# Edges sorted by class before they are ranked, and six instead of four of the eight key units merged to 256

## The diff under test

In `prepare` each edge becomes one 32-bit key (class + 2 in the upper bits, its word below). The keys are compared as floats and sorted on VectorE within each partition, as eight interleaved runs of 1024, in 55 stages that are issued between the steps of the normalisation of x. Dropped edges come last, and edges whose source is past the end come between them and the wanted ones. The farthest kept column and the farthest wanted column, over all partitions, go into registers: the loops that count, rank and scatter run to those instead of to all 8192 columns. The words go to DRAM in one DMA at the end of `prepare`. In `pool_rows`, `MERGED_UNITS` is 6 instead of 4: six of eight units go through the ten layers of `MERGE_PLAN` where they went through the two of `LAST_PLAN`, and the first eight stages of VectorE's merge work on half as many keys.

```diff
+RUNS = 8
+KEY_AT = 1 << 22
+DROPPED = 2 * TILES
+ALL_BELOW = 4.0
+WANTED_BELOW = 2.0 ** -62
+EDGE_STAGES = [(RUNS << n, RUNS << k) for n in range((ECOLS // RUNS).bit_length() - 1) for k in range(n, -1, -1)]
...
-MERGED_UNITS = 4
+MERGED_UNITS = 6
...
+                    t.then(nc.vector.tensor_scalar(code, code, float(DROPPED), 2.0, ALU.min, ALU.add))
+                    t.then(nc.vector.tensor_scalar(code, code, float(KEY_AT), None, ALU.mult))
+                    nc.vector.tensor_tensor(edge_keys_i[1][:, bass.ds(k * ECHUNK, ECHUNK)], code, word,
+                                            ALU.bitwise_or).then_inc(edges_read, 1)
...
+            def edge_stage(s):
+
+                p, k = EDGE_STAGES[s]
+                first = EDGE_STAGES.index((p, p))
+                source, target = edge_keys[(s - 1) % 2], edge_keys[s % 2]
...
+                if 2 * k == p:
+                    from_, to = (v.rearrange("p (n m w) -> p n m w", m=4, w=k)[:, :, 0::3, :]
+                                 for v in (edge_keys[first % 2], edge_keys[(first + 1) % 2]))
+                    nc.vector.tensor_copy(to, from_).then_inc(edge_idle, 1)
+                hi_in, lo_in = compared(source, p, k)
+                hi_out, lo_out = compared(target, p, k)
+                nc.vector.tensor_tensor(lo_out, hi_in, lo_in, ALU.max)
+                nc.vector.tensor_tensor(hi_out, hi_in, lo_in, ALU.min).then_inc(edge_sorted, 1)
...
+            for k in range(2 * N_X):
+                statistics(k)
+                for s in range(k * len(EDGE_STAGES) // (2 * N_X), (k + 1) * len(EDGE_STAGES) // (2 * N_X)):
+                    edge_stage(s)
+                normalise(k)
+
+            t.then(nc.vector.tensor_reduce(least, edge_keys[0].rearrange("p (j r) -> p j r", r=RUNS), AX.X, ALU.min))
+            for n, bound in enumerate((ALL_BELOW, WANTED_BELOW)):
+                last = nc.vector.tensor_scalar(below[:, n, :], least, bound, None, ALU.is_lt)
+            t.then(last)
+            nc.vector.tensor_reduce(reach, below, AX.X, ALU.add).then_inc(reach_ready, 1)
...
+            nc.vector.tensor_scalar(b.rounds_i[0:1, 0:2], b.rounds_i[0:1, 0:2], 5, None, ALU.logical_shift_right)
...
 def rank(nc, b):
...
-            with dve.Fori(0, SUPERS // 2) as i:
+            with dve.Fori(0, rounds) as i:
...
 def pool_rows(nc, b):
...
-            with pool.Fori(0, ECOLS // SCAT // 2) as i:
+            rounds = pool.value_load(b.rounds_i[0:1, 1:2], min_val=1, max_val=ECOLS // SCAT // 2)
+            with pool.Fori(0, rounds) as i:
```

More of the change, by code:

```diff
@@ L507, in build @@
     eps = sb("eps", [P, 3], F32)
+    rounds_i = sb("rounds_i", [P, 4], I32)
     counts = sb("counts", [P, 64], F32)
@@ L544, in build @@
         x2_d, x_t, xnt, xnt_d, y_d)
-    b.hk_d, b.net, b.many, b.last_row = hk_d, net, many, last_row
+    b.hk_d, b.net, b.many, b.last_row, b.rounds_i = hk_d, net, many, last_row, rounds_i
     prepare(nc, b)
@@ L559, in prepare @@
     edge_in = [sem(f"edge_in{s}") for s in range(2)]
-    word_out = [sem(f"word_out{s}") for s in range(2)]
-    words_made, edges_read = sem("words_made"), sem("edges_read")
+    word_out, words_made, edges_read = sem("word_out"), sem("words_made"), sem("edges_read")
+    edge_sorted, edge_idle, reach_ready, reach_turned, rounds_ready, counted = (
+        sem("edge_sorted"), sem("edge_idle"), sem("reach_ready"), sem("reach_turned"), sem("rounds_ready"),
+        sem("edges_counted"))
     hot_ready, hot_used = sem("hot_ready"), sem("hot_used")
@@ L567, in prepare @@
         sem("stats_ready"), sem("std_ready"), sem("normed"), sem("turned"), sem("turned_copied"))
-    dve_step = sem("dve_step_prepare")
+    dve_step, split = sem("dve_step_prepare"), sem("edge_split")
     hi_all = carve(HI_AT, [ECOLS + SUPER], BF16)
@@ L576, in prepare @@
     words = carve(at + 2048, [2, ECHUNK], I32)
+    edge_keys = [carve(14336, [ECOLS]), carve(HI_AT, [ECOLS])]
+    edge_keys_i = [carve(14336, [ECOLS], I32), carve(HI_AT, [ECOLS], I32)]
+    least = carve(HI_AT, [ECOLS // RUNS])
+    below = carve(HI_AT + 1024, [2, ECOLS // RUNS])
+    reach = carve(HI_AT + 3072, [2])
+    reach_f = carve(HI_AT + 3074, [4])
+    part = [carve(0, [2048], I32), carve(2048, [2048], I32)]
     hi4 = carve(at + 3072, [ECHUNK], I32)
@@ L644, in _ @@
             sp.wait_ge(weight_in, 16 * (EXPERTS + 1))
+            sp.wait_ge(words_made, 1)
+            sp.dma_start(b.words_d[:, :], edge_keys_i[0]).then_inc(word_out, 16)
+            sp.wait_ge(word_out, 16)
             for s in range(2):
                 sp.wait_ge(xt_out[s], 32 * N_X)
-                sp.wait_ge(word_out[s], 16 * N_E)
                 sp.wait_ge(x_in[s], 16 * (N_X + 1))
@@ L657, in _ @@
             nc.vector.memset(b.counts[:], 0.0)
-            nc.vector.memset(hi_all[:, ECOLS:], 512.0)
-            nc.vector.memset(low_all[:, ECOLS:], 0.0)
             dve.wait_ge(const_in, 16 * 8)
@@ L678, in _ @@
                     dve.wait_ge(edge_in[s], (i + 1) * 32)
-                    dve.wait_ge(word_out[s], i * 16)
                     dst, src = dst_in[:, s, :], src_in[:, s, :]
+                    word = words[:, s, :]
                     nc.vector.tensor_scalar(lo7, dst, P - 1, None, ALU.bitwise_and)
                     nc.vector.tensor_scalar(hi, dst, 7, None, ALU.logical_shift_right)
-                    t.then(nc.vector.tensor_scalar(words[:, s, :], src, float(TOKENS - 1), 256.0, ALU.min, ALU.mult))
@@ L685, in _ @@
-                    nc.vector.tensor_scalar(low_all[:, bass.ds(k * ECHUNK, ECHUNK)], lo7, 1.0, None, ALU.add)
+                    nc.vector.tensor_scalar(word, src, float(TOKENS - 1), 256.0, ALU.min, ALU.mult)
+                    t.then(nc.vector.tensor_scalar(code, src, float(TOKENS - 1), float(TILES), ALU.is_ge, ALU.mult))
                     nc.vector.tensor_scalar(beyond, hi, float(TILES), 8.0 * TILES, ALU.is_ge, ALU.mult)
-                    t.then(nc.vector.tensor_scalar(code, src, float(TOKENS - 1), float(TILES), ALU.is_ge, ALU.mult))
+                    nc.vector.tensor_tensor(word, word, lo7, ALU.bitwise_or)
@@ L688, in _ @@
                     t.then(nc.vector.tensor_tensor(code, code, hi, ALU.bitwise_or))
[L689 to L708, removed]
+                    t.then(nc.vector.tensor_tensor(code, code, beyond, ALU.max))
+                    t.then(nc.vector.tensor_scalar(code, code, float(DROPPED), 2.0, ALU.min, ALU.add))
+                    t.then(nc.vector.tensor_scalar(code, code, float(KEY_AT), None, ALU.mult))
@@ L709, in _ @@
+                    nc.vector.tensor_tensor(edge_keys_i[1][:, bass.ds(k * ECHUNK, ECHUNK)], code, word,
+                                            ALU.bitwise_or).then_inc(edges_read, 1)
+                    dve.wait_ge(edges_read, k + 1)
             x_base = base + 2 * N_E * STEPS
             X_STEPS = 7
[L711 to L726, removed]
-                    dve.wait_ge(turned, k)
[L729 to L732, removed]
@@ new lines, in edge_stage @@
+            def edge_stage(s):
+                p, k = EDGE_STAGES[s]
+                first = EDGE_STAGES.index((p, p))
+                source, target = edge_keys[(s - 1) % 2], edge_keys[s % 2]
+                if s == 0:
+                    dve.wait_ge(edges_read, 2 * N_E)
+                else:
+                    dve.wait_ge(edge_sorted, s)
+                if s > 2:
+                    dve.wait_ge(edge_idle, sum(q > RUNS and EDGE_STAGES.index((q, q)) + 1 < s
+                                               for q, at_ in EDGE_STAGES if q == at_))
+                if 2 * k == p:
[6 more added lines that the diff above has]
+                nc.vector.tensor_tensor(hi_out, hi_in, lo_in, ALU.min).then_inc(edge_sorted, 1)
@@ new lines, in statistics @@
+            def statistics(k):
+                s = k % 2
+                t = Tally(dve, dve_step, base=k * X_STEPS + x_base)
+                dve.wait_ge(x_in[s], (k // 2 + 1) * 16)
+                for q in range(4):
+                    last = nc.vector.bn_stats(stat[:, q, :], xs[s][:, q, :])
+                t.then(last)
+                dve.sem_inc(b.settled[0], 1)
+                for q in range(4):
+                    last = nc.vector.bn_aggr(mv[:, s, q, :], stat[:, q, :])
+                t.then(last)
+                nc.vector.tensor_scalar(var, mv[:, s, :, 1], LN_C_EPS, None, ALU.add).then_inc(stats_ready, 1)
@@ new lines, in normalise @@
+            def normalise(k):
+                s = k % 2
+                t = Tally(dve, dve_step, base=k * X_STEPS + x_base + 2)
+                dve.wait_ge(std_ready, k + 1)
+                newton(nc, t, rstd, rtmp, var, std[:, s, :])
+                if k > 0:
+                    dve.wait_ge(turned, k)
+                for q in range(4):
+                    last = nc.vector.tensor_scalar(xn[s][:, q, :], xs[s][:, q, :], mv[:, s, q, 0:1],
+                                                   rstd[:, q:q + 1], ALU.subtract, ALU.mult)
+                last.then_inc(normed, 1)
```

(127 more changed lines are left out.)

## The computation

```python
corr = jnp.einsum('bmf,bnf->bmn', x3, x3) / F          # x3: (4, 4096, 256), normalised
s = -jnp.sort(-corr, axis=-1)
ranks = jnp.round(jnp.linspace(1.0, M - 1, 256)).astype(jnp.int32)
x = x + jnp.take(s, ranks, axis=-1)
...
# src, dst: 1048576 random numbers below 65536, and 16384 tokens; self loops are appended
e = leaky_relu(a_src[src] + a_dst[dst], 0.2)           # a src past the end reads the last token
e_max = segment_max(e, dst, num_segments=16384)        # a dst past the end is dropped
ee = exp(e - e_max[dst])
alpha = ee / (segment_sum(ee, dst)[dst] + 1e-16)
agg = segment_sum(h[src] * alpha, dst) + b_gat
# layer norm, top 2 of 4 experts, out = sum of gate * expert(x)
```

## The kernel as it stood

| | |
|---|---|
| time, median of 3 | 30449.06 us |
| span of the profiled execution | 30706.0 us |
| PE busy | 26132.4 us (85%) |
| DVE busy | 27866.9 us (91%) |
| ACT busy | 20334.5 us (66%) |
| POOL busy | 19826.0 us (65%) |

### Its profile

One profiled execution on the slowest core, in us unless ns is written; L12 is line 12 of the kernel. 1 busy time (PEld: TensorE's weight loads), 2 busy tenths in 40 slices (PEclk: granted clock), 3 DMA queues, 4 the chain that ended last, 5 costly groups with the idle time before them and its releaser, 6 DMA issues. The chain is left out here.

```text
span 30706.0 us, 514061 instructions
## 1 busy us (share of the span) xinstructions
PE 26132.4 (85%) x182003; PEld 12435.8 (40%) x182004; DVE 27866.9 (91%) x31378; ACT 20334.5 (66%) x30319; POOL 19826.0 (65%) x9076
## 2 busy tenths in 40 slices
PE   3888889989999999999999999989999999982473
PEld 2555543333333333333333333333333333332473
DVE  6888858999999999999999999999999999996435
ACT  1777777767767767767776776767777777763720
POOL 0000007898888888888888888888888898402610
PEclk8999999999999999999999999999999999996655
DMA  2000000000000000000000000000000000000104
GB/s 93 2 2 2 2 19 4 7 7 7 7 7 7 12 7 7 7 7 7 7 12 7 7 7 7 7 6 7 13 7 7 7 6 7 7 5 13 15 11 136
DMA packets 651242, 393.57 MB, mean 13 GB/s; under 512 B 425132, under 2 KB 604336, under 8 KB 646448
## 3 DMA queue, kind: packets, MB, share of 16 engines
q1 hardware_dynamic: 338034, 311.42, 3.2%
q0 software_dynamic: 290304, 22.40, 1.1%
q10 hardware_dynamic: 20288, 25.70, 0.2%
HBM read 196.49 MB, written 162.34 MB: 12 GB/s over the span
## 5 line engine op out<-in xcount | busy, mean ns | idle before, releaser
L1584 POOL DMA_INDIRECT sorted_d<-word_s,place_s x8192 | 18974.3, 2316 | 2642.8 <-issue 2476.8
L1496 ACT ACTIVATE z<-psum 128x1024 f32<-128x1024 f32 x10089 | 10181.7, 1054 | 2004.0 <-PE psum L1223 1258.5
L1395 DVE TENSOR_TENSOR arena<-arena 128x1024 f32<-128x1024 f32 (+16 forms) x5760 | 10843.3, 1883 | 442.8 <-ACT arena L1492 397.0
L1396 DVE TENSOR_TENSOR arena<-arena 128x1024 f32<-128x1024 f32 (+16 forms) x5760 | 10837.1, 1881 | 0.0
L1223 PE MATMUL psum<-z,net 64*64 64x512 f32 x72504 | 9163.8, 601 | 140.3 <-ACT z L1496 111.2
L1496 ACT ACTIVATE cst<-psum 128x1024 f32<-128x1024 f32 x5015 | 5303.4, 1058 | 979.2 <-PE psum L1223 635.0
L1223 PE MATMUL psum<-cst,net 64*64 64x512 f32 x36040 | 4826.4, 602 | 77.9 <-ACT cst L1496 51.0
L1223 PEld LDWEIGHTS psum<-z,net 64*64 64x64 f32 x72504 | 2425.6, 131 | 5275.3 <-issue 5178.5
L1216 PE MATMUL psum<-rows,arena 128*128 128x256 f32 x8192 | 2017.6, 402 | 1629.4 <-ACT arena L1492 1597.1
L1578 POOL DMA_DIRECT2D word_s<-words_d x64 | 37.5, 586 | 4830.5 <-ACT cst L1496 4702.1
L1038 ACT ACTIVATE arena<-cst,arena 128x128 bf16<-128x128 f32 x8320 | 2632.8, 389 | 610.1 <-PE psum L966 513.4
(11 more groups left out here) (231 smaller groups left out, 23519.1 us busy)
## 6 DMA issues: line engine op xcount, KB each, us to landing
sorted_d<-word_s,place_s POOLq DMA_INDIRECT x8192
y_d<-ys SPq DMA_DIRECT2D x256, 256.0 KB
arena<-y_d SPq DMA_DIRECT2D x64, 1024.0 KB, 5.5
arena<-in_x SPq DMA_DIRECT2D x34, 512.0 KB, 5.1
x<-in_x SPq DMA_DIRECT2D x65, 256.0 KB
xnt_d<-arena SPq DMA_DIRECT2D x32, 512.0 KB, 3.1
hk_d<-arena SPq DMA_DIRECT2D x32, 512.0 KB, 4.3
arena<-hk_d SPq DMA_DIRECT2D x4, 4096.0 KB
```

Of the source, the lines that this page charges most:

```text
L1395: nc.vector.tensor_tensor(hi_out, hi_in, lo_in, ALU.max)
L1396: return nc.vector.tensor_tensor(lo_out, hi_in, lo_in, ALU.min)
L1496: last = nc.scalar.activation(flat, bank, ACT.Abs)
L1584: pool.indirect_dma_start(out=b.sorted_d[:, :], out_offset=bass.IndirectOffsetOnAxis(ap=place_s[:, s, j:j + 1], axis=0), in_=word_s[:, s, ...
```

## Timing with the edit

Change in run time: -8.1%.

The change takes the kernel from 30451.78 us to 27982.29 us (medians of four runs each; 27967.33 to 27993.34 after). The ratio is 0.919, 95% interval 0.9177 to 0.9203: 2469 us less.

What follows compares the result with a forecast made beforehand. Stages follow one another behind barriers, so each saves its own length; in pool_rows TensorE replaces VectorE as the limit. From 30449 us, rank -2420, prepare +100 and pool_rows -300 gave about 27830 us, range 27500 to 28150.

Steps and rivals of the forecast that it cites:

- Ranking saves 2420 us: In rank, the fullest run of 1024 edges keeps about 300, so 20 steps remain; 44 steps of 55 us go, 2420 us.
- Sorting costs 420 us of compares and 20 of copies: In prepare, 55 sorting stages cost 420 us and copies 20; with VectorE's idle time and less counting, +100 us.
- The scatter shrinks tenfold: The scatter on GpSimd shrinks tenfold, but GpSimd already ended before pool_rows did, so it saves nothing.
- In pool_rows 300 us go: In pool_rows VectorE saves 17 us a pair, but TensorE at 357 to 360 us becomes the limit: about 300 us saved.
- Sum: Whole kernel: 30449 - 2420 + 100 - 300, about 27830 us.
- The other side: If rank kept all 64 steps and pool_rows' added layers ran unoverlapped at 39 us a pair: near 31300 us; slower 0.01.

## Review

### Why the prediction held, and which of its terms missed

The forecast was 27830 us, 27500 to 28150; the kernel took 27982. The main cause of the outcome is the number of ranking steps. Edges that are sorted by class in each partition have the dropped three quarters behind the kept ones, so that most columns hold no kept edge in any partition, and `rank` runs 20 steps of 55 us instead of 64: the stage went from 3608 to 1180 us. With all 64 steps put back in the changed kernel, the time went back to 30463 us (one run). The total came out within the range because this term is nearly all of it: in the stage `pool_rows`, where the forecast's mechanism failed, the miss of 163 us is half of the range's half width.

- *Ranking saves 2420 us*: 2429 in the traces. The 20 steps were forecast from the fullest run of 1024 edges, with about 300 kept; 20 steps are what 289 to 320 would give.
- *Sorting costs 420 us of compares and 20 of copies, but prepare only grows by 100, since VectorE idles half of the loop it is put into*: 418, 21 and 102 us. The forecast gave the 100 us without a sum, so their closeness is in part luck. Idle time alone would not have held the sort: VectorE's idle time in the stage fell by 166 us (265 to 99), and 213 us of one-hots for counting went, as 14 of 16 chunks of edges are no longer counted, which the forecast had named. The row from which it read that VectorE idles half held 86 us of the next stage; in the loop itself VectorE was busy 133 of 335 us.
- *The scatter shrinks tenfold, which is worth nothing*: with the edges sorted and four merged units as before, the stage `pool_rows` was 4 us shorter in 23743. With six merged units it was 34 us shorter than with the long scatter; the cause of that stays open.
- *In pool_rows 300 us go, because VectorE falls to 346 us a pair and TensorE, at 357 to 360, becomes the limit*: this is the step that failed. The two amounts of work were nearly right (busy after the change: VectorE 344 us a pair, TensorE 355), but the pair took 361.6 us, longer than either, and the stage lost 137 us, not 300. (A pair is two of the tiles of rows that the stage works through, 64 pairs in all.) The limit was a loop through a third engine. VectorE's first merge stage releases ScalarE's copies of sorted keys; ScalarE takes the root `std` of the tokens' layer norm at a fixed place behind the first of these copies in its program, 40 us after it in the pair looked at; VectorE needs that root for the normalisation that stands behind its merge stage 8; and only at the end of VectorE's stages does the next first stage follow. The eight stages ahead of stage 8 are those that the change shortens, so VectorE came to the wait early: 337 us of waiting in 22 pairs, where it had been 26. ScalarE's copies in turn waited 117 us for VectorE, in 14 of the 22 pairs. With the normalisation moved two stages later the kernel took 27591 us, 391 less, TensorE was 99.5% busy, and ScalarE's copies waited 5 us. With this later place the two further merged units are worth 369 us, against 122 with the place of the change. The same move with four merged units gave 144 us only, as the wait there had been 47 us in 22 pairs.
- *Sum*: 152 us too low. The term of `pool_rows` missed by 163 us; ranking and sorting missed by 7 together the other way.
- *The other side, all 64 steps and the added layers unoverlapped at 39 us a pair, would end near 31300 us*: no row shown gives the 39 us. On top of TensorE's 338 us they make 377 us a pair, 13.4 more than 363.6 or 860 us in 64 pairs; so 31300 leaves out the 100 us of sorting, and no run took that way.

TensorE, 98.3% busy after the change, did not set the pace: with the later normalisation 386 us of the stage, 6 us a pair, went without any change to its work. The Trainium skill, "Perfetto Trace Analysis", section "Optimization Strategy", says to find the gaps of the engine in question and the semaphore that each waits for. The trace bears this out: VectorE's largest wait in total was that for `std`, 337 us in 22 pairs, and moving the place where `std` is used took 391 us off the kernel.

### What to carry to other kernels

Each engine's work in one round of a loop gives a lower bound for the round, and the order in which the engines wait for one another may keep it above all of them: before a stretch of an engine is shortened, look for the next result that it takes from another engine, and at what place of that engine's program order the result is made. If it is fixed there, move the place of use along with the change. And where a loop covers data of which only a part is kept, sorting the kept part to the front of every partition and running the loop to a bound that is read from the data pays if the sort costs less than the steps that go. Here 439 us of sorting made its stage 102 us longer, since it filled 166 us of idle time and spared 213 us of counting, and took 2429 us off the loop.

### What was not expected of the hardware

- A profiled execution can be longer than the kernel's time in one stage alone: the profile before has 257 us more in `segment_max` than after (1276 against 1019 us), with the same work, while the four timed runs before lie within 30445 to 30457 us and the profiled execution spans 30706. The cause stays open. Stages should be compared before spans are.
- Storing the edges' places at the end of `rank` in 64 pieces of 128 columns, two buffers in turn, took 83 us from the last reduction to the next stage's first matmul; the kernel before took 33 us with four pieces of 2048 columns. With 20 pieces of 128, as in the change, it is 37 us.
- TensorE's mean granted clock in the long stage rose with its busy share, 0.97 before, 0.99 after and 1.00 with the normalisation later, where 1.00 is the 2.4 GHz level and less a mix with the 1.2 GHz level. The means of its matmuls did not move (601, 600 and 600 ns in the layers on 64 by 64 tiles). In the kernel before, the low clock stood where TensorE had little to do, as in the second of these stretches, busy 2.4 of 20 us (length, PE, PEld, DVE, ACT, POOL, clock, DMA):

```profile
12300.00:12320.00 20.00, 20.00 (x140) 10.50 (x134) 20.00 (x10) 13.92 (x15) 17.25 (x10) 1.00 0.02 1
12320.00:12340.00 20.00, 2.44 (x16) 0.56 (x12) 19.77 (x45) 0.00 (x0) 16.65 (x12) 0.66 0.01 0
```
